# Cross attention with scores computed keys-first: maximum from the leading parts, sums by products with ones

## The diff under test

The step order is rewritten. A first product `S` of the leading parts alone still has queries on the partitions; two more rows of the operand carry the mask. VectorE only takes its extreme per query. `MT` transposes these extremes into one row, which ScalarE copies into the operand of the full scores (`LOW`). `ST` computes the full scores with keys on the partitions and queries along the row, mask and maximum already in the product, and ScalarE takes exp from PSUM straight into the layout that `PV` reads. The transposes `PT` and their copies go. Row sums: GpSimd adds the first two of three parts of the probabilities (`FOLD`), and TensorE multiplies the result and the third part with ones (`SUM`), beside `PV` in the output bank. `R` goes; VectorE transposes, inverts and widens the sums itself. Parts of queries and keys that have to stand on other partitions are moved by DMA (`KEYS`, `QUERIES`, `BARS`), with three buffers of keys. The mask is loaded a batch at a time, memory is laid out anew, and the load of `w_down` for the experts now waits for the last head. The core of the diff:

```diff
     pe_order = Order(B, UNITS, {
-        "S": (UNITS, -2.25), "K": (PAIRS, -5.75), "Q": (PAIRS, -7.25), "V": (PAIRS, -4),
-        "R": (PAIRS, 5.25), "PV": (PAIRS, 5), "PT": (UNITS, 0.75), "OUT": (1, 37.75),
+        "K": by_pair(-7.5), "Q": by_pair(-5.9), "S": by_pair(-5.4, -5.25, -3.65, -1.85), "MT": by_pair(-1.05),
+        "ST": by_pair(0, 2.3, 3.45), "V": by_pair(-1), "PV": by_pair(4.85), "SUM": by_pair(4.86), "OUT": (1, 36.3),
...
# GpSimd
-                pool.tensor_tensor(k_parts[dst, i // 2 % 2, h, :], k_raw[src, :],
-                                   k_parts[src, i // 2 % 2, h, :].bitcast(F32), ALU.subtract).then_inc(k_ready, 1)
...
+                pool.tensor_tensor(halves[:, :, :, :], probs[:, n % 2, 0, :, :, :], probs[:, n % 2, 1, :, :, :],
+                                   ALU.add).then_inc(summed_up, 1)
...
# ScalarE
-                nc.scalar.activation(probs[:, i % 4, :], masked[:, i % 4, :], ACT.Exp, scale=-1.0,
-                                     bias=low[:, i % 4:i % 4 + 1],
-                                     accum_out=sums[:, pair % 4, i // 2 % 2, i % 2:i % 2 + 1]).then_inc(exp_done, 1)
-            if kind == "PT":
...
+            if kind == "LOW":
...
+                for h in range(2):
+                    nc.scalar.activation(q_low[first_row[h], n % 3, h, :], ps[first_row[h], O_BANK + (n + 1) % 2, 0:S],
+                                         ACT.Copy).then_inc(low_rows, 1)
...
+                nc.scalar.activation(probs[:, n % 2, part, :, :, :].rearrange("p h j q -> p (h j q)"),
+                                     slot(slots.place("ST", b, i)), ACT.Exp, scale=-1.0).then_inc(exp_done, 1)
...
# VectorE
-                dve.tensor_tensor_reduce(masked[:, i % 4, :], slot(slots.place("S", b, i), KEYS), bar[:, par, :], 1.0, 3e38,
-                                         ALU.add, ALU.min, low[:, i % 4:i % 4 + 1]).then_inc(masked_ready, 1)
...
+                dve.tensor_reduce(low[:, n % 2, t, at:at + 1], slot(slots.place("S", b, i), KEYS),
+                                  AX.X, ALU.min).then_inc(low_ready, 1)
...
# TensorE
             if kind == "S":
...
                 for lo, hi in ((0, C), (C, KEYS)):
-                    for part in range(2):
-                        last = nc.tensor.matmul(slot(s, hi - lo, lo), q_parts[:, pair % 2, h, part, t * P:(t + 1) * P],
-                                                k_parts[:, pair % 2, h, lo:hi], start=part == 0, stop=part == 1)
+                    last = nc.tensor.matmul(slot(s, hi - lo, lo), q_edge[:, n % 2, h, t * P:(t + 1) * P],
+                                            keys[:, n % 3, h, EDGE, lo:hi], start=True, stop=True)
...
-            if kind == "PT":
-                pe.wait_ge(exp_done, b * UNITS + i + 1)
-                for j in range(KT):
-                    last = nc.tensor.transpose(slot(s, P, j * P), probs[:, i % 4, j * P:(j + 1) * P], ident[:, :])
-                last.then_inc(full["PT"], 1)
+            if kind == "MT":
...
+                for t in range(T):
+                    last = nc.tensor.transpose(ps[0:XD + 1, O_BANK + (n + 1) % 2, t * P:(t + 1) * P], low[:, n % 2, t, :],
+                                               ident[:, :])
+                last.then_inc(full["MT"], 1)
+            if kind == "ST":
...
+                for h in range(2):
+                    for jj in range(2):
+                        cols = slice((2 * part + jj) * P, (2 * part + jj + 1) * P)
+                        o = slot(s, S, h * BANK + jj * S)
+                        nc.tensor.matmul(o, keys[:, n % 3, h, BOTH, cols], q_both[:, n % 2, h, :], start=True, stop=False)
+                        last = nc.tensor.matmul(o, keys[:, n % 3, h, EDGE, cols], q_low[:, n % 3, h, :], start=False, stop=True)
+                last.then_inc(full["ST"], 1)
...
-            if kind == "R":
-                pe.wait_ge(wide_ready, b * PAIRS + i + 1)
-                for j in range(T):
-                    last = nc.tensor.transpose(slot(s, P, j * P),
-                                               rsum_wide[:, i % 2, j, :, :].rearrange("p h c -> p (h c)"), ident[:, :])
-                last.then_inc(full["R"], 1)
+            if kind == "SUM":
+                pe.wait_ge(summed_up, n + 1)
+                for at in range(4):
+                    for h in range(2):
+                        part = probs[:, n % 2, 2, h, at, :] if at < 2 else halves[:, h, at - 2, :]
+                        last = nc.tensor.matmul(ps[own[h], O_BANK + n % 2, S:2 * S], m.ones[:, 0:XD], part,
+                                                start=(at == 0), stop=(at == 3), skip_group_check=True)
+                last.then_inc(full["SUM"], 1)
...
# loads for the experts
-        sp.wait_ge(*c.transposed)
+        sp.wait_ge(*c.scored)
...
+        sp.wait_ge(*c.heads_ready)
         sp.dma_start(w_down[:, 0, :, :], m.sw2.rearrange("(k p) d -> p k d", p=P)).then_inc(m.loaded_down, 16)
```

More of the change, by code:

```diff
@@ L55, in __init__ @@
         due = []
-        for kind, (count, first, *step) in starts.items():
-            for i in range(count):
-                at = first + i * (step[0] if step else units / count)
+        for kind, given in starts.items():
+            if isinstance(given, list):
+                times = given
+            else:
+                count, first, *step = given
+                times = [first + i * (step[0] if step else units / count) for i in range(count)]
+            for i, at in enumerate(times):
                 due.append((at % units, kind, int(-(at // units)), i))
@@ L169, in decoder_layer @@
         top.enter_context(cross)
-        keep_all = sb(cross, "keep_all", [P, B, C // 4], U32)
+        keep = sb(cross, "keep", [P, 2, C // 4], U32)
         wk_hi = sb(cross, "wk_hi", [P, INNER], F32R)
@@ L240, in _ @@
                 emit, more = c.scalar(act), e.scalar(act)
-                a.scalar(act, emit, {B: steps(emit, "Q", 1, 5, 1) + steps(emit, "K", 1, 5.5, 1)})
-                c.act_order.run(emit, {-1: steps(emit, "V", 1, 29.4, 1), 1: steps(more, "UP", r.FIRST, 2, 2), last: steps(more, "EXP", 1, 27, 1), B: steps(more, "H", r.AHEAD, 5, 1)},
-                                left=[("Q", 0, 0), ("K", 0, 0), ("V", 0, 0)])
+                a.scalar(act, emit, {B: steps(emit, "K", 1, 5, 1) + steps(emit, "Q", 1, 5.5, 1)})
+                c.act_order.run(emit, {1: steps(more, "UP", r.FIRST, 2, 2), last: steps(more, "EXP", 1, 27, 1), B: steps(more, "H", r.AHEAD, 5, 1)},
+                                left=[("Q", 0, 0), ("K", 0, 0)])
                 for at in range(r.FIRST, NE):
@@ L271, in _ @@
                 emit, more = c.tensor(pe), e.tensor(pe)
-                a.tensor(pe, emit, {B: steps(emit, "Q", 1, 4.5, 1) + steps(emit, "K", 1, 4.6, 1)})
-                c.pe_order.run(emit, {-1: steps(emit, "V", 1, 30, 1), B: steps(more, "H", r.AHEAD, 2, 1)}, left=[("Q", 0, 0), ("K", 0, 0), ("V", 0, 0)])
+                a.tensor(pe, emit, {B: steps(emit, "K", 1, 4.5, 1) + steps(emit, "Q", 1, 4.6, 1)})
+                c.pe_order.run(emit, {B: steps(more, "H", r.AHEAD, 2, 1)}, left=[("Q", 0, 0), ("K", 0, 0)])
                 e.order.run(more, left=ahead, between={0: [(6.5, lambda: more("XT", last, last % 2, 0)), (8, lambda: more("LOGITS", last, last % 2, 0))]})
@@ L436, in sync @@
         sp.dma_start(w_rt[:, :], m.w_router).then_inc(loaded_rest, 16)
-        sp.dma_start(keep_all[:, :, :], m.mask.rearrange("b c -> (b c)").partition_broadcast(P)
-                     .rearrange("p (b c) -> p b c", b=B)).then_inc(loaded_rest, 16)
+        for b in range(2):
+            wait(sp, m.loaded_keep, 16 * b)
+            sp.dma_start(m.keep[:, b, :], m.mask[b].partition_broadcast(P)).then_inc(m.loaded_keep, 16)
     def gpsimd(pool, between=None):
@@ L735, in cross_attention @@
     UNITS = XH * T
+    PARTS = 3
+    BOTH, EDGE = 0, 1
     Q_SCALE = -float(XD) ** -0.5
[L738 to L749, removed]
+    ctx_in, bar, normed, y_hi, y_lo = early.ctx_in, early.bar, early.normed, early.y_hi, early.y_lo
+    y = normed[:, :, :].rearrange("p k d -> p (k d)")
+    vals, moments = early.vals, early.moments
+    keys, q_edge, q_both, q_low = early.keys, early.q_edge, early.q_both, early.q_low
+    probs = sb(mem, "xprobs", [P, 2, PARTS, 2, 2, S])
+    halves = sb(mem, "xhalves", [P, 2, 2, S])
+    sb(mem, "xunused", [P, 2, S])
+    low = sb(mem, "xlow", [P, 2, T, XD + 1])
+    sums = sb(mem, "xsums", [P, S])
+    rsum = sb(mem, "xrsum", [P, S // 32])
+    rsum_t = sb(mem, "xrsum_t", [P, S])
     heads_t = sb(mem, "xheads_t", [P, PAIRS, S])
+    own = (slice(0, XD), slice(XD, P))
+    other = (slice(XD, P), slice(0, XD))
+    first_row = (slice(XD, XD + 1), slice(0, 1))
+    second_row = (slice(XD + 32, XD + 33), slice(32, 33))
     bar_zeroed = sem("x_bar_zeroed")
@@ L759, in cross_attention @@
     normed_ready = sem("x_normed_ready")
-    full = {k: sem(f"x_{k}_full") for k in ("TC", "TX", "K", "Q", "V", "S", "PT", "R", "OUT")}
```

(147 more changed lines are left out.)

236 lines of the change are left out of this document (102 added, 134 removed).

## The computation

```python
xn, ln_lat = layer_norm(x, g1, b1), layer_norm(latents, g2, b2)
q = ln_lat @ Wq                                   # 256 queries
k, v = split(concatenate([xn, ln_lat], axis=1) @ Wkv)   # 512 + 256 = 768 keys
weight = einsum('bhld,bhnd->bhln', q * scale, k * scale)
weight = where(mask, weight, -finfo.max)          # masks the 512 context keys only
weight = softmax(weight, axis=-1)
out = einsum('bhln,bhnd->bhld', weight, v)        # then heads side by side, @ Wout
```

## Baseline

| | |
|---|---|
| median time | 1143.45 us |
| span of the profiled execution | 1141.7 us |
| TensorE (PE) busy | 1099.8 us (96%) |
| TensorE weight loads (PEld) busy | 946.0 us (83%) |
| VectorE (DVE) busy | 881.5 us (77%) |
| ScalarE (ACT) busy | 735.3 us (64%) |
| GpSimd (POOL) busy | 538.2 us (47%) |
| mean granted TensorE clock | 0.999 of full speed |

### One profiled run, no edit

The page is one execution under the profiler, slowest core; times in us unless marked ns, Lnnn a source line. Parts: engine busy times, 40 slices in busy tenths (PEclk is TensorE's granted clock), DMA queues, the critical chain, the costliest instruction groups (busy, mean ns, idle before and its releaser), DMA issues.

```text
span 1141.7 us, 27503 instructions
## 1 busy us (share of the span) xinstructions
PE 1099.8 (96%) x8781; PEld 946.0 (83%) x8781; DVE 881.5 (77%) x2789; ACT 735.3 (64%) x1755; POOL 538.2 (47%) x881
## 2 busy tenths in 40 slices
PE   6999988999999999999999999999999999999997
PEld 6888876788887887887888888788888887999997
DVE  7999998877787777777877878877878776655555
ACT  6999997767666766766665775665767565322221
POOL 4666774544564365446456445544644432410101
PEclk9999999999999999999999999999999999999999
DMA  2000011000000000000000000000000003000000
GB/s 93 7 7 11 7 44 37 3 11 1 1 1 11 1 1 11 1 1 11 2 1 1 11 2 1 1 1 2 1 2 1 2 1 91 8 10 6 6 11 11
DMA packets 14684, 12.39 MB, mean 11 GB/s; under 512 B 1360, under 2 KB 13648, under 8 KB 14416
## 3 DMA queue, kind: packets, MB, share of 16 engines
q1 hardware_dynamic: 14128, 10.43, 3.1%
q10 hardware_dynamic: 416, 0.20, 0.1%
HBM read 9.57 MB, written 1.05 MB: 9 GB/s over the span
## 4 chain that ended last, share of the span: by engine, by line
PE 63%; POOL 7%; issue 4%; ACT 1%; DVE 1%; POOLq 0%; DVEq 0%; ACTq 0%
PE ps L1163 12%; PE ps L1152 12%; PE ps L1146 11%; PE ps L1568 5%; POOL xk_parts L890 3%; PE ps L1549 3%; PE ps L1550 3%; PE ps L1551 3%; PE ps L1178 3%; PE ps L1136 2%; PE ps L1137 2%; PE ps L1138 2%; PE ps L1171 2%; PE ps L1118 2%; PE ps L1120 1%
## 5 line engine op out<-in xcount | busy, mean ns | idle before, releaser
L890 POOL TENSOR_TENSOR xk_parts<-k_raw,xk_parts 64x768 fp32r<-64x768 f32 x128 | 236.0, 1844 | 313.2 <-DVE xk_parts L1009 310.5
L1033 DVE CUSTOM_DVE_ANT_0 xmasked<-ps,bar 128x768 f32<-128x768 f32 x256 | 244.2, 954 | 4.3 <-issue 0.6
L946 ACT ACTIVATE xprobs<-xmasked,xlow 128x768 f32<-128x768 f32 x256 | 238.2, 931 | 1.3 <-DVE xlow L1033 1.0
L1146 PE MATMUL ps<-xk_parts,xq_parts 128*128 128x512 f32 (+1 forms) x1024 | 232.7, 349 | 2.8 <-ACT k_raw L926 1.5
L1152 PE MATMUL ps<-ident,xprobs 128*128 128x128 f32 x1536 | 215.1, 276 | 5.6 <-DVE xlow L1033 5.4
L1146 PEld LDWEIGHTS ps<-xk_parts,xq_parts 128*128 128x128 f32 x1024 | 173.7, 189 | 29.0 <-ACT k_raw L926 3.2
L1152 PEld LDWEIGHTS ps<-ident,xprobs 128*128 128x128 f32 x1536 | 168.8, 140 | 15.3 <-DVE xlow L1033 10.2
L1163 PE MATMUL ps<-xprobs_t,xvals 128*64 128x256 f32 x1536 | 179.9, 383 | 1.1 <-issue 1.1
L1163 PEld LDWEIGHTS ps<-xprobs_t,xvals 128*64 128x64 f32 x1536 | 104.8, 137 | 57.9 <-issue 11.9
L1038 DVE COPY xprobs_t<-ps 128x768 f32<-128x768 f32 x128 | 121.6, 950 | 2.0 <-PE ps L1152 2.0
L926 ACT ACTIVATE k_raw<-ps 128x768 f32<-128x768 f32 x64 | 52.0, 812 | 102.5 <-PE ps L1120 89.6
(11 more groups left out here) (246 smaller groups left out, 2531.4 us busy)
## 6 DMA issues: line engine op xcount, KB each, us to landing
ctx_in<-in_ctx SPq DMA_DIRECT2D x8, 256.0 KB, 3.4
w_rest<-in_L_ffn_w SPq DMA_DIRECT2D x2, 768.0 KB, 5.7
raw_kv<-in_L_xattn_Wkv SPq DMA_DIRECT2D x1, 1024.0 KB, 5.3
out<-state SPq DMA_DIRECT2D x8, 128.0 KB, 1.8
x_in<-in_x SPq DMA_DIRECT2D x7, 128.0 KB, 2.1
raw_q<-in_L_xattn_Wq SPq DMA_DIRECT2D x1, 512.0 KB, 6.1
wout<-in_L_xattn_Wout SPq DMA_DIRECT2D x1, 512.0 KB, 3.9
keep_all<-in_mask_BxS_bk SPq DMA_DIRECT2D x1, 512.0 KB, 5.1
```

The source lines that it names most:

```text
L890: pool.tensor_tensor(k_parts[dst, i // 2 % 2, h, :], k_raw[src, :], k_parts[src, i // 2 % 2, h, :].bitcast(F32), ALU.subtract).then_inc(k_ ...
L946: nc.scalar.activation(probs[:, i % 4, :], masked[:, i % 4, :], ACT.Exp, scale=-1.0, bias=low[:, i % 4:i % 4 + 1], accum_out=sums[:, pair ...
L1033: dve.tensor_tensor_reduce(masked[:, i % 4, :], slot(slots.place("S", b, i), KEYS), bar[:, par, :], 1.0, 3e38, ALU.add, ALU.min, low[:, i ...
L1146: last = nc.tensor.matmul(slot(s, hi - lo, lo), q_parts[:, pair % 2, h, part, t * P:(t + 1) * P], k_parts[:, pair % 2, h, lo:hi], start=pa ...
```

## Expected

TensorE, busy 98.65 of 100 us, was taken to bound cross attention. Per pair 5.8 us go and 6.3 come, 20 to 30 us over 64 pairs; less at best 8 us, plus a few for dependences and fill: 1170 us, range 1150 to 1190.

## Timing with the edit

New time over old: 1.132, so slower.

The changed kernel takes 1293.99 us (median of 4 runs, 1292.69 to 1295.24) against 1143.33 us before, beside which it ran: 150.7 us longer, ratio 1.132, 95% interval 1.130 to 1.133. The prediction was 1170 us, range 1150 to 1190 us.

The account below looks back on a forecast made before the run.

Parts of the forecast that it names:

- The step that failed: Cross attention: VectorE and ScalarE, not the limit, lose work; this returns only TensorE's idle 1.35 us in 100, at best 8 us.
- the new dependences: Moves by DMA and the extreme before the full scores; with longer fill and late `w_down` load, a few us together.
- TensorE's added work: Per pair of heads in cross attention: 6.3 us added against 5.8 us removed, 0.5 us more.
- The term for the products with ones: Row sums on TensorE: eight float32 products per pair, run as 16 instructions like those of the values, 1.73 us.
- The forecast of 20 to 30 us over the stage: TensorE's net extra over 64 pairs: 30 us, or about 20 with transposes nearer 0.2 us and small products nearer their columns.
- The start: Start of the cross attention stage: a longer fill, within a few us together with new dependences and the late `w_down` load.
- The strongest way to the other side: Relieved engines give back over 0.4 us a pair, products with ones pack under 0.11 us: near 1135 us; chance of faster 0.12.

## Afterwards

### Why the prediction was wrong

The direction was right and the size wrong: 1170 us was forecast, with at most 1190 us, and the kernel takes 1294 us, 150.7 us more than before.

**The main cause is the order of VectorE's steps.** With the same work, two moves in that order give back 72.3 of the 150.7 us: the division of the heads by their sums put behind the reductions of scores, 1294.0 to 1244.9 us; then the steps of the layer norms and of the mask put into the time in which VectorE stood idle, 1244.9 to 1221.7 us. In a plain pair of heads (one without layer norm steps or the output product) VectorE stands 2.59 us, for the most part while TensorE multiplies with the ones, and then has 5.1 us of steps in a row. The rest of the queries stands behind the first step of the division, the two reductions that free PSUM for TensorE come last, and TensorE stands 0.90 us for the one and 0.58 us for the other, 1.48 us a pair. In that pair it waited for no other engine and for no DMA. The Trainium skill, page "DVE: scalar operands, raw-bit mode, write accounting and state across instructions", section "5. Flops that outlive an instruction", says that VectorE has one queue, worked off in order. The trace agrees: a reduction whose scores TensorE had issued by 577.75 us began at 579.60 us, behind the division.

**The step that failed** was the argument that VectorE and ScalarE were not the limit and lost work, so that relieving them could only return TensorE's idle time, and that the new dependences cost a few us in all. It went by averages. VectorE's share did fall, from 78 to 60 us in 100, while TensorE's idle time rose from 1.35 to 8.0 us in 100. It is not the gap of VectorE alone: the old kernel had one too, 2.26 us in a plain pair in which TensorE waited for nothing. The new one has a block of 4.5 us on TensorE (the products with values and with ones) that gives VectorE nothing new to do, and right behind it TensorE needs the rest of the queries and two reductions, while VectorE's order puts the division before them. Less TensorE work is worth nothing there: with three of nine products of the value projection left out, 0.35 us a pair, the changed kernel still took 1294.8 us. With the division moved, the same cut shortened a plain pair by the whole 0.35 us, from 12.31 to 11.96 us, but not the three of eight pairs that carry layer norm steps or the output product.

**TensorE's added work was about right.** The forecast was 0.5 us a pair. Without its waits the pair takes 13.35 - 1.48 = 11.87 us against 11.16 us before, so 0.7 us; with the division moved it is 12.31 us less about 0.55 us of waiting, so 0.6 us. The term for the products with ones, 1.73 us, stands in the trace to the digit, and it counts in full once VectorE's order is mended: half of these products left out took a pair from 12.31 to 11.46 us and the kernel from 1244.9 to 1191.6 us. The forecast of 20 to 30 us over the stage for all the added work should have been about 40 us.

**What is left with both moves**, 78.4 us over the kernel before, splits by the first and last product with the values. The steady part is 804.6 us against 750.9 us, 53.7 us or 0.85 us for each of 63 intervals. A plain pair is 1.15 us longer than before, 0.6 us of added work and about 0.55 us of a wait for the rest of the queries that neither move took away; whether a further change of VectorE's order would was not tested. The two pairs with layer norm steps are nearly back, 12.6 and 13.2 us against 12.5 and 13.0 us. The start is 20.7 us late, and what follows the last pair is 4.0 us longer. The start was to cost, with the late load of `w_down`, a few us, and this term too was mis-sized: the start alone cost 20 us. Twelve memsets take GpSimd from 184.66 to 198.4 us, self attention's last step waits behind them, and TensorE's granted clock is down to 0.50 in the changed kernel between 199 and 205 us; then come a move of the mask, 1.65 us, and the filling of the new chain. Of the 20.7 us, 9.3 us lie before the output product of self attention (201.22 against 191.93 us), where the memsets hold it, and 11.4 us between it and the first product with the values. Putting the memsets after self attention's last step started that output product 8 us earlier and gained nothing clear, 1243.7 against 1244.9 us, because the first scores need what they set. How the 11.4 us divide between the move, the clock and the filling was not separated. The 4 us at the end were not tested either; in the trace the products with ones of the last pair, 1.73 us, are among them.

**The strongest way to the other side** was that the relieved engines give back small stalls and the products with ones pack tighter. Neither happened: the stalls grew, and 16 such instructions take the same 1.73 us as 16 of those with the values.

### What to carry to other kernels

An engine with spare time on average can still set the pace. Before pricing a change by the busiest engine, lay one period out: find the longest block in which that engine feeds nobody, and the queue that the others must work off right after it. In that queue the steps that free a buffer or release the busy engine go first, and those that only finish a result go last. And cut a little work from the busiest engine as a test: if the time does not move, look at who ends its waits.

### What the runs showed of the hardware that was not expected

A memset of GpSimd costs by the length of a row, not by partitions: one row and 64 rows of 2304 elements both took 2.01 us, one row of 512 elements 0.52 us (timeline of GpSimd, changed kernel).

```profile
184.66 2.01 POOL L895 MEMSET xkeys<- 64x2304 f32 x1
...
191.54 2.01 POOL L902 MEMSET xkeys<- 1x2304 f32 x1
193.61 0.52 POOL L902 MEMSET xq_edge<- 1x512 f32 x1
```

The wait at the start costs twice. TensorE did almost nothing from 189 to 199 us, and its granted clock was 0.50 right after (stretches of the changed kernel; columns as above):

```profile
189.00:199.00 10.00, 0.70 (x16) 0.26 (x8) 0.95 (x1) 1.96 (x4) 9.46 (x10) 0.66 0.00 0
199.00:205.00 6.00, 4.42 (x18) 3.78 (x18) 2.48 (x6) 0.38 (x1) 0.03 (x1) 0.50 0.00 0
```

The 16 instructions of the output product of self attention held the chain 3.77 us there, against 1.89 us one batch earlier, at 172.69 us. The Trainium skill, page "TensorE: Matmul & The Clock Gate", section "Part 1: The HAM clock gate (the "warmup" mystery)", says that TensorE runs either at 2.4 GHz or at half of it, by how busy it has been, and the trace agrees with its 0.50 right after the idle time.

The clock also fell inside the steady part. With the value products cut and the division moved, it was 0.89 over 15 us of one pair in which TensorE had stood 1.59 us. With the division moved alone, TensorE stood 1.25 us in the same pair, and the clock over its 15 us was 1.00. The stretch with the cut:

```profile
384.56 0.39 PE L1195 MATMUL ps<-xq_both,xkeys 128*128 128x256 f32 x1 [1.59 <-DVE xlow L1058]
```

```profile
380.00:395.00 15.00, 13.20 (x91) 10.35 (x90) 9.60 (x15) 7.27 (x10) 4.91 (x3) 0.89 0.20 48
```
